# Inputs and clearing reordered, sums taken while writing, and gate weights applied ahead of the last product

## The edit

Inputs: the angle table comes first in its own transfer, issued by ScalarE; the slabs of stage 2 come before most of `att`, and `down0` in more parts. Clearing: VectorE clears half of `kz`, and GpSimd waits with the other padded tiles until the angles are done. Splits: slab 0 is split in four pieces instead of two. Stage 1: the first norm's square root is begun earlier, by a step made of two TENSOR_SCALAR; the projection for the keys of stage 3 moves behind slab 0. Norms b, q and c: the row sum comes from `accum_out` of the add that makes the row, the centred rows go to the transpose at once, and the squares of q and c are summed by ScalarE. Routers: logits are read unscaled, from PSUM for layer 0. Stage 4: the activations are multiplied by their gate weights (`weighted`, with rows made by transposes of a broadcast column) ahead of the second product, so that all experts, the shared one and the biases add up in one bank, and one add ends the kernel.

```diff
             sp.dma_start(ctx_s[:], ctx_in).then_inc(ctx_loaded, 16)
-            sp.dma_start(tok_s[:], tok_in).then_inc(tok_loaded, 16)
-            sp.dma_start(att_s[:], att_in).then_inc(att_loaded, 16)
-            for i, (lo, n) in enumerate(SLABS):
+            sp.dma_start(tok_s[:, ANGLES.stop:], tok_in[:, ANGLES.stop:]).then_inc(tok_loaded, 16)
+            def slab(i):
+                lo, n = SLABS[i]
                 part = slice(2 * DC * lo, 2 * DC * (lo + n))
                 sp.dma_start(hid0_s[:, part], hid0_in[:, part]).then_inc(slab_loaded[i], 16)
-            full = N0 // P
-            sp.dma_start(down0_s[:, 0:full], down0_in[0:full * P].rearrange("(k p) n -> p k n", p=P)).then_inc(down0_loaded, 16)
-            sp.dma_start(down0_s[0:hid0(full), full], down0_in[full * P:N0]).then_inc(down0_loaded, 16)
+            for i in range(3):
+                slab(i)
+            sp.dma_start(att_s[:, ATT["wkv"]], att_in[:, ATT["wkv"]]).then_inc(wkv_loaded, 16)
+            for i in range(3, len(SLABS)):
+                slab(i)
+            full, cut = N0 // P, 2 * SLAB // P
+            sp.dma_start(down0_s[:, 0:cut], down0_in[0:cut * P].rearrange("(k p) n -> p k n", p=P)).then_inc(down0_loaded[0], 16)
+            sp.dma_start(down0_s[:, cut:full], down0_in[cut * P:full * P].rearrange("(k p) n -> p k n", p=P)).then_inc(down0_loaded[1], 16)
+            sp.dma_start(down0_s[0:hid0(full), full], down0_in[full * P:N0]).then_inc(down0_loaded[1], 16)
+            sp.dma_start(att_s[:, ATT["wkv"].stop:], att_in[:, ATT["wkv"].stop:]).then_inc(att_loaded, 16)
...
             g.memset(stir[:], 1.0).then_inc(stir_set, 1)
-            for i in range(2):
-                g.memset(top2[i][:], LOWEST)
-            g.memset(spare[:], 0.0)
+            g.memset(spare[:], 0.0).then_inc(spare_set, 1)
             g.memset(zero[:], 0.0).then_inc(zero_set, 1)
-            g.memset(ones[:], 1.0).then_inc(ones_set, 1)
-            g.memset(comb[1][:], 1.0)
+            g.memset(comb[1][:], 2.0)
+            g.memset(kz_words[:, KZ_CUT:], 0.0).then_inc(kz_set, 1)
+            pool.wait_ge(ang_ready, 1)
             g.memset(qa[:, :, MAXROW:SLOT], 0.0)
             g.memset(ka[:, :, :, MAXROW + 1:SLOT], 0.0)
             g.memset(ka[:, :, :, MAXROW:MAXROW + 1], 1.0)
             g.memset(va[:, :, :, HD + 1:SLOT], 0.0)
             g.memset(va[:, :, :, HD:HD + 1], 1.0).then_inc(slots_set, 1)
-            g.memset(kz[:].rearrange("p j g s -> p (j g s)").bitcast(F32), 0.0).then_inc(slots_set, 1)
-            for s, k in PIECES0:
+            for n, (w, k) in enumerate(FIRST):
+                part = first_piece(w, k)
+                pool.wait_ge(hid0_high[0], n + 1)
+                g.tensor_tensor(hid0_l[:, part], hid0_s[:, part], hid0_h[:, part], ALU.subtract).then_inc(hid0_low[0], 1)
...
+            def gate1():
+                pe.wait_ge(gate_split, 2)
+                for c in range(DC):
+                    rows = slice(c * P, (c + 1) * P)
+                    last = products(GATE[1], (xnT_h["c"][:, rows], xnT_l["c"][:, rows]), (gate_h[:, c], gate_l[:, c]), c == 0, c == DC - 1)
+                last.then_inc(gate_psum[1], 1)
...
-            stirred(1, 6)
+            stirred(5, 6)
...
-            stirred(1, 6)
+            stirred(5, 2)
...
                 mm(ENERGY[t], qT0[:, t * P:(t + 1) * P], kT0[:], start=True, stop=True).then_inc(energy_psum, 1)
+            stirred(5, 2)
...
             last.then_inc(attT_psum, 1)
+            stirred(5, 2)
...
-            pe.wait_ge(att_loaded, 16)
-            for t in range(KT):
-                last = mm(K1[:, t], ctxT[:, t * P:(t + 1) * P], wkv[:, 0:D], start=True, stop=True)
-            last.then_inc(k_psum, 1)
-            stirred(0, 6)
+            stirred(5, 4)
+            def context_keys():
+                pe.wait_ge(wkv_loaded, 16)
+                for t in range(KT):
+                    last = mm(K1[:, t], ctxT[:, t * P:(t + 1) * P], wkv[:, 0:D], start=True, stop=True)
+                last.then_inc(k_psum, 1)
...
             hidden0(0)
-            hidden0(1)
+            context_keys()
             context_values(0)
             context_values(1)
+            hidden0(1)
...
-                mm(ROW, ones[:], diag[:], start=True, stop=True).then_inc(row_psum, 1)
-            def down1(i):
-                c = ORDER1[i]
-                if i == 0:
+                pe.wait_ge(factor_ready, 1)
+                tr(ROW, factor["c"][:].to_broadcast([P, P]), ident).then_inc(row_psum, 1)
+            def weight_rows():
+                pe.wait_ge(comb_ready[1], 1)
+                pe.wait_ge(row_ready, 1)
+                for x in range(E):
+                    last = tr(ROWS[:, x], comb[1][:, x:x + 1].to_broadcast([P, P]), ident)
+                last.then_inc(rows_psum, 1)
+                tr(COMB_T, comb[1][:], ident).then_inc(combT_psum, 1)
+            def down1(n):
+                if n == 0:
                     pe.wait_ge(w2_low, 2)
-                for n, piece in enumerate(PIECES1):
-                    if i == piece.start:
-                        pe.wait_ge(act1T_low, n + 1)
-                if c == 1:
-                    pe.wait_ge(row_ready, 1)
-                if YE_PLACES <= c < E:
-                    pe.wait_ge(y_ready, c - YE_PLACES + 1)
-                last = products(SHARED1 if c >= E else ye_place(c), (act1T_h[:, i], act1T_l[:, i]), (w2_h[:, c], w2_l[:, c]),
-                                c <= E, c < E)
-                if c < E:
-                    last.then_inc(ye_psum, 1)
-            stirred(0, 9)
+                if n < LATE:
+                    pe.wait_ge(act1T_low, n + 1)
+                else:
+                    pe.wait_ge(late_low, n - LATE + 1)
+                for i in range(PIECES1[n].start, PIECES1[n].stop):
+                    c = ORDER1[i]
+                    last = products(Y2, (act1T_h[:, i], act1T_l[:, i]), (w2_h[:, c], w2_l[:, c]), i == 0, i == NC1 - 1)
+                if n == len(PIECES1) - 1:
+                    last.then_inc(y2_psum, 1)
+            def biases():
+                pe.wait_ge(b2_loaded, 16)
+                pe.wait_ge(combT_ready, 1)
+                mm(Y2, combT[:], b2_s[:], start=False, stop=False)
...
             hidden1(0)
+            gate1()
+            hidden1(1)
             factor_row()
-            hidden1(1)
             hidden1(2)
-            gate("c", 1)
             hidden1(3)
             hidden1(4)
+            hidden1(5)
+            weight_rows()
             down1(0)
-            hidden1(5)
+            hidden1(6)
             down1(1)
-            for i in range(NC1 - E, NC1):
-                down1(i)
-                if ORDER1[i] == 1:
-                    pe.wait_ge(comb_ready[1], 1)
-                    tr(COMB_T, comb[1][:], ident).then_inc(combT_psum, 1)
-                if ORDER1[i] == E // 2:
-                    pe.wait_ge(b2_loaded, 16)
-                    pe.wait_ge(combT_ready, 1)
-                    mm(SHARED1, combT[:], b2_s[:], start=False, stop=True).then_inc(shared1_psum, 1)
+            biases()
+            for n in range(SHARED_PIECES, len(PIECES1)):
+                down1(n)
...
             act(spare[:, 1:2], spare[:, 0:1], ACT.Sin)
-            sc.wait_ge(tok_loaded, 16)
-            copy(ident16[:], ident).then_inc(ident16_ready, 1)
-            sc.wait_ge(qk0_psum, 2)
-            act(kT0[:], K0, ACT.Identity, bias=bk).then_inc(k0_ready, 1)
             sc.wait_ge(ang_ready, 1)
             act(trig[:], ang[:], ACT.Sin).then_inc(trig_ready, 1)
             act(spare[:, 2:3], spare[:, 0:1], ACT.Exp)
+            sc.wait_ge(tok_loaded, 16)
+            copy(ident16[:], ident).then_inc(ident16_ready, 1)
             for t in range(KT):
                 sc.wait_ge(nmax0_ready, t + 1)
                 act(att[:, t], ENERGY[t], ACT.Exp, bias=nmax0[:, t:t + 1], accum_out=sum0[:, t:t + 1]).then_inc(att_exp, 1)
             turn("a", range(DC))
-            split0(0, 0)
+            sc.wait_ge(slab_loaded[0], 16)
+            first_high(0, 0)
             sc.wait_ge(attT_psum, 1)
             copy(attT[:, 0], ATT_T[0]).then_inc(attT_ready[0], 1)
-            split0(0, 1)
+            first_high(0, 1)
+            first_high(1, 0)
+            first_high(1, 1)
             split0(1, 0)
+            turn_high("b")
             split0(1, 1)
+            turn_rows("b")
...
+            act(attn, xb[:], ACT.Square, bias=less_q[:], accum_out=square_q[:]).then_inc(square_q_ready, 1)
+            turn("q", range(DC))
...
+            act(xnT["c"][:], xc[:], ACT.Square, scale=rstd["q"][:, 0:1], bias=less_c[:], accum_out=square_c[:]).then_inc(square_ready, 1)
+            turn_high("c")
+            sc.wait_ge(row_psum, 1)
+            copy(row[:], ROW).then_inc(row_ready, 1)
...
+            def apart_step(s, to):
+                link(v.tensor_scalar(newton[s][:], to[:], to[:, 0:1], nhalf[s][:, 0:1], ALU.mult, ALU.mult))
```

(200 more changed lines are left out.)

148 lines of the change are left out of this document (87 added, 61 removed).

## The computation

```python
# x (4, 256, 256), ctx (4, 256, 128), pos (4, 256, 2)
ln = lambda x: (x - x.mean(-1)) / sqrt(x.var(-1) + 1e-5)
# 1: attention map of the context, applied to the rows of x
q, k = ctx @ Wq.T + bq, ctx @ Wk.T + bk
x = x + "blm,bmn->bln"(ln(x), softmax(q @ k.T))
# 2: 8 experts of width 176, top 2 of softmax, and a shared one of 352
h = ln(x); s = softmax(h @ gate.T); combine = top2(s)
x = x + sum_e combine_e * ((silu(h @ Wg_e) * (h @ Wu_e)) @ down_e) + shared(h)
# 3: attention over ctx, 32 heads of 8, axial rotation of q and k by pos
x = x + softmax(rot(ln(x) @ Wq1) @ rot(ctx @ Wk1).T / sqrt(8)) @ (ctx @ Wv1) @ Wout + bout
# 4: 8 experts of width 128, softmax over the top 2, and a shared one of 256
h = ln(x); g = softmax(top2(h @ gate1))
out = x + sum_e g_e * (gelu(h @ w1_e + b1_e) @ w2_e + b2_e) + shared(h)
```

## Where the time went without the edit

| | before |
|---|---|
| time, median of 3 runs | 86.15 us (84.4 to 86.16) |
| profiled execution: time, span of its slowest core | 84.39 us, 82.6 us |
| PE busy (share of the span) | 66.8 us (81%) |
| DVE | 58.9 us (71%) |
| ACT | 43.1 us (52%) |
| POOL | 53.8 us (65%) |
| DMA | 10.23 MB, mean 124 GB/s |
| chain that ended last, by engine | PE 40%, DVE 39%, ACT 8%, issue 4%, DMA 4%, POOL 1% |

### One profiled run, no edit

One profiled execution on the slowest core, in us unless ns is written; L12 is line 12 of the kernel. 1 busy time (PEld: TensorE's weight loads), 2 busy tenths in 40 slices (PEclk: granted clock), 3 DMA queues, 4 the chain that ended last, 5 costly groups with the idle time before them and its releaser, 6 DMA issues.

```text
span 82.6 us, 1581 instructions; the slowest of 8 cores (81.7 to 82.6 us)
## 1 busy us (share of the span) xinstructions
PE 66.8 (81%) x544; PEld 43.3 (52%) x544; DVE 58.9 (71%) x174; ACT 43.1 (52%) x104; POOL 53.8 (65%) x64
## 2 busy tenths in 40 slices
PE   3995645974897499999979849999999888998910
PEld 1451414722464376898837225666675324996600
DVE  0099969998989979621288999687825288599890
ACT  6030967762595291524175129688874524399500
POOL 7995007999287049999920999999999910056500
PEclk9999996599999999999999999999999999999996
DMA  1999999999999897300002241000000000000001
GB/s 28 278 198 290 304 301 336 352 317 357 349 310 210 264 330 250 122 7 0 0 16 54 61 99 32 8 0 0 8 0 0 0 0 0 8 0 0 4 0 64
DMA packets 5402, 10.23 MB, mean 124 GB/s; under 512 B 425, under 2 KB 4114, under 8 KB 5394
## 3 DMA queue, kind: packets, MB, share of 16 engines
q1 hardware_dynamic: 5394, 10.13, 40.6%
HBM read 9.47 MB, written 0.13 MB: 116 GB/s over the span
## 4 chain that ended last, share of the span: by engine, by line
PE 40%; DVE 39%; ACT 8%; issue 4%; DMA 4%; POOL 1%; SPq 0%; DVEq 0%; ACTq 0%
PE bank L493 7%; PE bank L467 6%; PE bank L604 6%; PE bank L588 5%; DVE rstd_a L919 5%; PE bank L566 4%; DMA tok_s<-in_tok 4%; DVE turns L968 3%; ACT hid_l L880 3%; PE bank L482 2%; DVE picked L961 2%; PE bank L616 2%; ACT hid_l L883 2%; PE bank L626 2%; ACT L754 2%
## 5 line engine op out<-in xcount | busy, mean ns | idle before, releaser
L359 POOL TENSOR_TENSOR hid_l<-hid_s,hid_h 128x768 f16<-128x768 f32 (+1 forms) x8 | 12.4, 1572 | 11.3 <-ACT hid_h L739 11.3
L406 PE MATMUL bank<-stir 128*128 128x512 f16 x41 | 11.8, 421 | 1.3 <-POOL stir L340 1.3
L1063 DVE TENSOR_REDUCE qa<-bank 128x4 f16<-128x1024 f32 x8 | 9.5, 1224 | 1.9 <-PE bank L566 1.9
L843 ACT ACTIVATE hid_h<-bank 128x512 f32<-128x512 f32 x16 | 9.6, 606 | 2.3 <-PE bank L588 2.2
L378 POOL TENSOR_TENSOR w_l<-w_s,w_h 128x1280 f16<-128x1280 f32 x4 | 10.5, 2613 | 0.2
L373 POOL TENSOR_TENSOR w_h<-w_s,zero 128x1280 f16<-128x1280 f32 x4 | 9.3, 2315 | 0.0
L739 ACT CAST hid_h<-hid_s 128x768 f16<-128x768 f32 (+1 forms) x10 | 7.6, 780 | 2.6 <-DMA hid_s<-in_hid 2.6
L397 POOL TENSOR_TENSOR hid_l<-hid_l 128x256 f16<-128x256 f32 (+1 forms) x6 | 3.5, 589 | 8.2 <-ACT hid_l L883 8.1
L406 PEld LDWEIGHTS bank<-stir 128*128 128x128 f16 x41 | 4.2, 106 | 5.7 <-issue 1.7
L493 PE MATMUL bank<-down_s,act0T 128*128 128x256 f32 (+1 forms) x28 | 6.7, 379 | 0.0
L588 PE MATMUL bank<-qmT,kz 128*128 128x128 f16 x64 | 5.6, 219 | 0.2
(11 more groups left out here) (221 smaller groups left out, 169.6 us busy)
## 6 DMA issues: line engine op xcount, KB each, us to landing
hid_s<-in_hid SPq DMA_DIRECT2D x4, 768.0 KB, 13.1
w_s<-in_w SPq DMA_DIRECT2D x2, 1280.0 KB, 14.2
down_s<-in_down SPq DMA_DIRECT2D x1, 1664.0 KB, 18.3
att_s<-in_att SPq DMA_DIRECT2D x1, 773.0 KB, 7.1
hid_s<-in_hid SPq DMA_DIRECT2D x1, 448.0 KB, 15.4
ctx_s<-in_ctx SPq DMA_DIRECT2D x1, 257.0 KB, 2.7
kz<-kaT SPq DMA_DIRECT2D x8, 32.0 KB, 1.9
kz<-kaT SPq DMA_DIRECT2D x4, 64.0 KB, 2.0
```

The source lines that it names most:

```text
L359: g.tensor_tensor(hid0_l[:, part], hid0_s[:, part], hid0_h[:, part], ALU.subtract).then_inc(hid0_low[s], 1)
L406: mm(bank[:, k, 0:512], stir[:, 0:P], stir[:], start=True, stop=True)
L843: act(wT[:, i % WRING].rearrange("p j t q -> p (j t q)"), logits_place(i).rearrange("p j t q -> p (j t q)"), ACT.Exp, scale=SCALE).then_in ...
L1063: v.tensor_reduce(qa[:, HG * g:HG * (g + 1), MAXROW], natural_place(g), X, ALU.max, negate=True).then_inc(nmax_ready, 1)
```

## A guess before measuring

VectorE's serial chain was taken to bound up to the second stage, then TensorE, then small VectorE and ScalarE steps last. Savings 6.4 + 0.3 + 2.0 = 8.7 us, about 0.7 kept back, gave 77.5 us, range 75.0 to 80.8.

## On the chip

Run time went up by 2.3%.

| | before | after |
|---|---|---|
| time, median of 4 runs each | 86.16 us (84.4 to 86.31) | 86.34 us (85.97 to 86.72) |
| undisturbed runs, after over before | | 1.023, 95% interval 1.015 to 1.032 |
| profiled execution: time, slowest span | 84.39 us, 82.6 us | 86.38 us, 84.6 us |
| spans of the 8 cores | 81.7 to 82.6 us | 77.5 to 84.6 us |
| PE, DVE, ACT, POOL busy | 66.8, 58.9, 43.1, 53.8 us | 67.4, 57.2, 43.3, 51.8 us |

What follows compares the result with a forecast made beforehand.

Steps and rivals of the forecast that it cites:

- the queries' norm: Third stage: the norm of the queries was to save about 0.3 us.
- the heads nothing: Third stage: the heads were to add no saving to the sum.
- a lower clock in the first stage only: First stage: a lower granted clock, covered with late slabs and queueing of small steps by about 0.7 us kept back.
- First and second stage: From the start through the second stage: earlier weights and shorter chains were to move the second stage's 13 us forward by 6.4 us.
- the exponential of the attention map: First stage: freed of the angle chain, it was to hang on context projections read at about 7.4 instead of 10.01: 2.6 us.
- the root of the first norm: First stage: its three Newton updates, made of TENSOR_SCALAR and begun early, were to leave the path: 2.5 us.
- the second norm's rows: Second norm: its rows were no longer to wait for their moments: 0.6 us.
- The transposes behind the first slab: Router: TensorE, with about 6.8 us of projections ahead, was to reach the transpose near 21.4 instead of 27.87.
- Last stage: From the add at 65.95 to the last: direct centring 0.9 us, one bank instead of eight weighted adds 1.1 us; together 2.0.
- The way named to the other side: Slabs and splits bound the second stage, TensorE's clock falls in gaps, weighted rows lengthen the last stage: 86 us.

## Afterwards

### Why the prediction was wrong: one small split against GpSimd in the heads

The forecast was 77.5 us, faster; measured were 86.34 us and a ratio of 1.023 (1.015 to 1.032), slower. The main cause of the outcome is the float16 split of the last router's weights, `gate_h` and `gate_l`, which the change put on VectorE between the last maximum of the heads and the fetch of their results. With nothing but that split moved ahead of the second stage's last add (and `eps_c`, a small constant for the last norm, made in one step) the kernel took 80.42 us, ratio 0.948. Put alone into the kernel before, it made that one 6.4% slower.

- **The step that failed: "Third stage: the queries' norm gives about 0.3 us, the heads nothing."** The heads were left out of the sum because their matmuls and maxima don't change. But the change adds two operations to VectorE's path there, at a time when GpSimd is busy nearly without a break with the splits of w1 and w2. They took 2.01 and 2.58 us on the slowest core, where each takes about 0.2 us when nothing stands against it; the fetch came 4.7 us after the last maximum, where it had come at once; TensorE stood 4.1 us. With GpSimd waiting for them at that same place they took 0.16 to 0.21 us, and the kernel 80.95 us. The forecast had used this very reading in the first stage (2.70 us for `turns`, 1.35 us for a Newton update against GpSimd) to count savings, and not looked for it in what the change adds. The Trainium skill has a rule for it (page "SBUF — State Buffer", section "Who interferes with whom"): VectorE and GpSimd share a port pair as an exclusive lock, and what contends for it is a copy or cast of VectorE in a two-port mode, or an operation with two SBUF inputs against a GpSimd one that reads SBUF. The trace agrees: `gate_h` is a cast, `gate_l` has two SBUF inputs, GpSimd's splits read SBUF, and each of the two ended within 0.1 us of the GpSimd operation beside it. Whether the cast ran in a two-port mode the trace does not show.
- **The clock was not in the sum.** In that stall or behind it TensorE fell to half clock, 1.2 GHz, on seven of eight cores of the changed kernel. On the slowest core (PE, PEld, DVE, ACT, POOL busy, then the clock):

```profile
60.00:62.00 2.00, 0.00 (x0) 0.00 (x0) 1.97 (x3) 0.00 (x0) 1.38 (x1) 0.50 0.00 0
62.00:64.00 2.00, 1.74 (x18) 1.47 (x22) 0.54 (x2) 0.59 (x2) 0.00 (x0) 0.50 0.00 0
64.00:66.00 2.00, 2.00 (x30) 1.23 (x26) 0.49 (x2) 0.50 (x2) 0.00 (x0) 0.50 0.00 0
```

  TensorE does nothing in the first window, and pays in the next two. From the fetch to the last add of stage 3, `xc`, that core took 7.93 us, the one that never fell 6.21. The forecast expected a lower clock in the first stage only, and kept back 0.7 us for it, late slabs and small steps together. There the kernel before had it, on its slowest core as follows:

```profile
14.00:16.00 2.00, 2.00 (x7) 1.55 (x6) 1.93 (x3) 1.28 (x2) 2.00 (x2) 0.50 0.99 335
```

  There it cost little: the product that runs at half clock ended 2.5 us before the residual add that needs it, which waits for VectorE's Newton steps.
- **The queries' norm: a second collision that the sum did not have.** The forecast was 0.3 us saved. From the second stage's last add to the first maximum of the heads the kernel before took 7.10 us on its slowest core, the changed one 8.54 us (6.6 to 8.7 us over its cores). There GpSimd's first split of w1 waits 3.4 us for its weights and starts 0.7 us behind that add; before, it started 1.3 us ahead of it and was over when the norm's centring began:

```profile
36.17 2.47 POOL L399 TENSOR_TENSOR w_h<-w_s,zero 128x1280 f16<-128x1280 f32 x1 [3.38 <-DMA w_s<-in_w]
...
37.35 1.30 DVE L1136 SCALAR_TENSOR_TENSOR newton_q<-rstd_q,nhalf_q 128x1 f32<-128x1 f32 x1
...
38.88 0.22 DVE L1136 SCALAR_TENSOR_TENSOR newton_q<-rstd_q,nhalf_q 128x1 f32<-128x1 f32 x1
```

  On two cores the split holds the first Newton step (1.30 and 1.87 us instead of 0.22), on five the centring `xn_q` (1.13 to 2.12 us instead of 0.35), on one nothing.
- **A second fall of the clock, its cause open.** Three of eight cores are at half clock between 41 and 50 us. With the gate split moved away this stays on three cores, with spans of 77 to 79 us beside 75 to 77 us. All twelve cores that fell in this stretch, over the profiled executions of the changed kernel and four of its variants, had had the centring or the first Newton step stretched to 1.1 to 2.4 us just before; in the profiled execution of the kernel before neither was stretched on any core, and no core fell there. That ties it to the second collision but does not show it: other cores with one of the two stretched to up to 2.3 us kept their clock, and no run took this collision out. Likewise at the fetch: TensorE stood 2.30 us on the core whose clock stayed and 2.31 us on one whose clock fell. With the change's idle matmuls in stage 1 left out, six cores fell in the first stages instead and the other two still in the heads, at no gain in time (80.55 us, against 80.42 us with them in).
- **First and second stage: about 1 us too much, and the parts were off both ways.** The first residual add came at 12.42 us instead of 17.85, 5.4 us earlier where 5.1 were forecast. That is close by luck: the exponential of the attention map, freed of a 2.70 us step against GpSimd (now 0.19), came 1.6 us earlier and not 2.6, and the root of the first norm, whose Newton updates fell from 1.35 to 0.23 us, gave 3.8 us and not 2.5. The 0.6 us for the second norm's rows did not come: from that add to their transpose it takes 1.76 us, as before (1.75), since the centring there now takes 0.99 instead of 0.49 us. The transposes behind the first slab, forecast near 21.4 us, came at 21.35. The second stage ended 5.3 us earlier on the slowest core (3.9 to 5.7 us over the eight), not 6.4: behind those transposes TensorE waits another 1.04 us for the second slab's activations, on every core, which the sum had not.
- **Last stage: forecast 2.0 us, measured 1.5** (14.01 to 12.54 us from `xc` to the last add).
- **The way named to the other side** was slabs and weights as a new bound, 86 us. The time was hit by luck, the mechanism was another: in the second stage TensorE's one long wait was the 1.04 us above, on every core, and the last stage got shorter. The transfer that came late was that of w1: GpSimd waited 3.4 us for it, and its first split fell into the queries' norm.

With the collision at the fetch taken out, the rest of the change is worth 5.2% (ratio 0.948), 4.0 us under the 84.39 us of the kernel before beside it. The forecast was about 8 us under its base, so 80.42 us falls within the stated range, but half of the forecast saving is still missing on the slowest core. The cores of its profiled execution that kept their clock in the heads span 74.9 to 76.6 us against 82.6 for the slowest before, 6 to 7.7 us less: most of what is missing goes with the second fall of the clock, the rest with the mis-sized terms.

### What to carry to other kernels

Before adding a small operation to VectorE, look at what GpSimd does at that moment: on two engines that block each other the cost of an operation can be what is left of the other engine's, here up to 2.6 us for 16 columns. Put it where GpSimd stands, or let GpSimd wait, if its work has slack. Look as well at what the change only moves in time: behind a stage that ends 5 us earlier, the queries' norm met other work of GpSimd here. Then read the spans of all cores: here a spread of 7 us between cores with the same program came from collisions and the clock, and the slowest core, not the mean, is the time.

### What the runs showed of the hardware

- Whether two operations collide is a matter of phase, that is, of which moment of the other engine's row they fall on. In one execution of the kernel before with only the split added, it cost five cores 0.35 us and three 4.5 us, by where GpSimd stood in its row of 2.3 and 2.6 us operations.
- A very small operation is hit as hard as a large one: a SCALAR_TENSOR_TENSOR on 128x1 took 1.30 us beside GpSimd and 0.22 us alone, a TENSOR_SCALAR on 128x256 up to 2.43 us beside it and 0.35 us alone.
- Idle matmuls meant to hold the clock can cost more than they hold: ten of them ahead of the first transpose of the queries took 2.32 us on the cores at full clock and 3.84 us on one whose clock had already fallen, and the kernel went from 80.42 to 82.59 us. The Trainium skill (page "TensorE: Matmul & The Clock Gate", section "What's actually happening") has the array's clock gated at half rate by how busy it was lately; on the slowest core of the changed kernel the rows agree, at 0.50 in and behind a stretch in which TensorE stood 4.1 us. The rows do not settle which core falls: in the same execution one stood 2.30 us and kept its clock (span 77.5 us), another stood 2.31 us and lost it (79.2 us).
